# Edge records stored 128 rows at a time over more stages; the softmax's shift diagonal on ScalarE

**Profile.** One profiled execution on the slowest core, in us unless ns is written; L12 is line 12 of the kernel. 1 busy time (PEld: TensorE's weight loads), 2 busy tenths in 40 slices (PEclk: granted clock), 3 DMA queues, 4 the chain that ended last, 5 costly groups with the idle time before them and its releaser, 6 DMA issues. The chain is left out here.

```text
span 5687.7 us, 102374 instructions
## 1 busy us (share of the span) xinstructions
PE 4306.7 (76%) x38854; PEld 2883.3 (51%) x38854; DVE 3070.5 (54%) x6010; ACT 1797.7 (32%) x4764; POOL 4052.0 (71%) x3669
## 2 busy tenths in 40 slices
PE   1940899954888888846777777748867599999997
PEld 1940788842555555532222222236656366666665
DVE  4940899933666666622222222269911277777775
ACT  0000444432444444421111111112200255555553
POOL 0587799967777777757777777638865477777774
PEclk9975899967999999975555555558888599999998
DMA  2201244334555555532222232223377222222222
GB/s 71 34 5 33 100 143 155 138 89 112 136 139 138 138 138 137 137 54 53 53 60 58 53 65 53 51 74 115 104 272 300 47 59 60 69 59 65 64 60 58
DMA packets 339734, 532.45 MB, mean 94 GB/s; under 512 B 208656, under 2 KB 239438, under 8 KB 323096
## 3 DMA queue, kind: packets, MB, share of 16 engines
q1 hardware_dynamic: 209353, 312.02, 17.1%
q0 software_dynamic: 128512, 213.37, 16.5%
q10 hardware_dynamic: 1386, 0.58, 0.0%
HBM read 413.06 MB, written 112.00 MB: 92 GB/s over the span
## 5 line engine op out<-in xcount | busy, mean ns | idle before, releaser
L216 POOL DMA_INDIRECT edge_rows<-edge_rec,slot x825 | 1013.9, 1229 | 359.4 <-issue 302.3
L3363 POOL DMA_INDIRECT slot_far<-far_rows,slot_rec x882 | 851.6, 966 | 326.6 <-issue 268.0
L2661 POOL DMA_INDIRECT one_src_rows<-one_rows,win_src x882 | 859.9, 975 | 275.6 <-issue 268.6
L2361 POOL DMA_INDIRECT head_src_rows<-head_rows,win_src x882 | 839.8, 952 | 272.1 <-issue 256.7
L3547 DVE TENSOR_TENSOR slot_z<-slot_ps_rep,slot_hid 128x384 f32<-128x384 f32 x1176 | 573.2, 549 | 301.3 <-PE slot_ps_rep L3406 301.3
L1900 PE MATMUL dense_ps_made<-dense_cell,dense_row 128*128 128x250 f32 x2500 | 548.5, 378 | 24.5 <-POOL dense_cell L1883 15.2
L2381 PE MATMUL head_ps_m<-ident,head_src_rows 128*128 128x128 f32 x1764 | 356.3, 288 | 227.8 <-DMA head_src_rows<-head_rows,win_src 225.4
L1900 PEld LDWEIGHTS dense_ps_made<-dense_cell,dense_row 128*128 128x128 f32 x2500 | 469.1, 190 | 103.8 <-ACT dense_full L1914 36.0
L2512 DVE TENSOR_TENSOR head_pos<-head_ps_m,head_small 128x384 f32<-128x384 f32 x588 | 300.3, 552 | 362.9 <-ACT head_small L2460 344.0
L3416 PE MATMUL slot_ps_y<-slot_z,w_z 128*64 128x192 f32 x4704 | 448.5, 333 | 0.7 <-ACT slot_i L3486 0.7
L2680 PE MATMUL one_ps_m<-ident,one_src_rows 128*128 128x128 f32 x294 | 139.9, 476 | 363.9 <-DMA one_src_rows<-one_rows,win_src 363.9
(11 more groups left out here) (357 smaller groups left out, 9356.8 us busy)
## 6 DMA issues: line engine op xcount, KB each, us to landing
gcn_share<-dense_ew SPq DMA_DIRECT2D x50, 1562.5 KB, 16.1
dense_ew<-dense_full SPq DMA_DIRECT2D x25, 1562.5 KB, 5.6
dense_rel<-dense_full SPq DMA_DIRECT2D x25, 1562.5 KB, 9.6
soft_share<-dense_rel SPq DMA_DIRECT2D x25, 1562.5 KB, 7.0
head_rel_b<-win_rel SPq DMA_DIRECT2D x98, 288.0 KB
one_rel_b<-win_rel SPq DMA_DIRECT2D x98, 288.0 KB, 3.5
head_src_rows<-head_rows,win_src POOLq DMA_INDIRECT x882
one_src_rows<-one_rows,win_src POOLq DMA_INDIRECT x882
```

What stands on the lines that cost most here:

```text
L216: pool.indirect_dma_start(self.edge_rows, bass.IndirectOffsetOnAxis(ap=self.slot[:, t:t + 1], axis=0), self.edge_rec[:, t, :], None, bound ...
L2361: pool.indirect_dma_start(src_rows[:, s, t, :], None, rows, bass.IndirectOffsetOnAxis(ap=core.win_src[:, w, t:t + 1], axis=0)).then_inc(ro ...
L2661: pool.indirect_dma_start(src_rows[:, s, t, :], None, core.one_rows[t % GROUPS % 2], bass.IndirectOffsetOnAxis(ap=core.win_src[:, w, t:t + ...
L3363: pool.indirect_dma_start(far[:, s, t, :], None, core.far_rows, bass.IndirectOffsetOnAxis(ap=rec[:, w % RECS, t, 0:1], axis=0)).then_inc(r ...
```

**Old kernel.**

| what | value |
|---|---|
| median of three runs | 5683.84 us (5679.61 to 5686.3) |
| profiled execution: its own time; its span | 5689.51 us; 5687.7 us |
| TensorE matmul busy | 4306.7 us, 76% |
| VectorE busy | 3070.5 us, 54% |
| ScalarE busy | 1797.7 us, 32% |
| GpSimd busy | 4052.0 us, 71% |
| granted TensorE clock, mean | 0.81 of full speed |
| records stored in `edge_slots` | from 179 us; 825 stores, the last at 4454 us |

**Task.**

```python
h = relu(layernorm(x)); x = x + L0(h)   # two attention convolutions, 4 heads and then 1
h = relu(layernorm(x)); x = x + L1(h)   # softmax over el[src] + er[dst] + rel_w[type], weighted sum
h = relu(layernorm(x)); x = x + L2(h)   # two rounds of weighted neighbour sums
h = relu(layernorm(x)); x = x + L3(h)   # a small network on every edge, summed by source node

def _L1_gnn_ref(nfeat, src, dst, etype, ...):
    e = el[src] + er[dst] + rel_w[etype]
    e_exp = jnp.exp(e - segment_max(e, dst)[dst])
    a = e_exp / segment_sum(e_exp, dst)[dst]
    return scatter_add(a[:, None] * nfeat[src], dst)

def _L3_gnn_ref(p, idx_i, idx_j, basis, ...):      # idx_i = src, idx_j = dst
    p1 = jnp.tanh(p @ pp_W + pp_b)
    h = (concat(p1[idx_i], p1[idx_j]) @ pi_W1 + pi_b1) @ pi_W2      # per edge, 64 x 8
    i1 = einsum('ecb,eb->ec', h.reshape(-1, 64, 8), basis)
    return p.at[idx_i].add(jnp.tanh(i1 @ ii_W + ii_b))
```

**Change tried.** The record tiles get 128 partitions. Partitions 96 to 127 are filled with zeros and places in spare rows behind the table before partitions 0 to 124 are written, so that the last three of each tile go to spare rows, and each store has 128 rows. The counts of stores in the stages change, and more stages get some: the batches of `edge_slots` 50 to 35 each, the records 25 to 15, the first table stage 85 to 75 with 8 in the norm ahead of it, the second table stage 45 to 35, a softmax chunk 5 to 4, the neighbour sums 130 to 135, and 8 to 12 in other small stages. The dense build keeps 1.5 a round. About 62 in place of 17 are left for `slot_uv`.

In the softmax the diagonal of the shift is made on ScalarE instead of VectorE, and the results of a chunk are taken out one chunk later.

```diff
-SOFT_PUTS = 5
+SPARE = P - 96
+SOFT_PUTS = 4
...
-        self.slot = sb("slot", [ET, TILES], I32)
-        self.edge_rec = sb("edge_rec", [ET, TILES, EDGE], I32)
+        self.slot = sb("slot", [P, TILES], I32)
+        self.edge_rec = sb("edge_rec", [P, TILES, EDGE], I32)
...
-        self.edge_rows = dram("edge_rows", [GWINS * GE, EDGE], I32)
+        self.edge_rows = dram("edge_rows", [GWINS * GE + SPARE * TILES, EDGE], I32)
...
-def normalise(core, tag, h_t):
+def normalise(core, tag, h_t, puts=0):
...
+            @block.gpsimd
+            def _(pool):
+                core.put_edges(pool, puts)
...
-                core.put_edges(pool, 25)
+                core.put_edges(pool, 15)
                 pool.wait_ge(lined, 16 * 10)
...
                 for c in range(NT + 2):
+                    if c < NT:
+                        act.wait_ge(shift_set, c + 1)
+                        if c >= 2:
+                            act.wait_ge(shift_wide, c - 1)
+                        act.activation(diag[:, c % 2, :], core.ident[0:ET, 0:ET], ACT.Copy, scale=shift[:, c % 2:c % 2 + 1]
+                                       ).then_inc(diag_set, 1)
...
+                    if c >= 2:
+                        v.wait_ge(diag_set, c - 1)
                     v.tensor_scalar(best[:, b], best[:, b], ends[:, c, 1:2], None, ALU.add).then_inc(based, 1)
...
-                    v.wait_ge(shift_set, c + 1)
-                    if c >= 2:
-                        v.wait_ge(shift_wide, c - 1)
-                    v.tensor_scalar(diag[:, c % 2, :], core.ident[0:ET, 0:ET], shift[:, b], None, ALU.mult
-                                    ).then_inc(diag_set, 1)
...
-                for c in range(NT + 4):
+                for c in range(NT + 5):
...
-                    if c >= 4:
-                        take_out(c - 4)
+                    if c >= 5:
+                        take_out(c - 5)
...
-                core.put_edges(pool, 130)
+                core.put_edges(pool, 135)
...
-        normalise(core, "norm1_win", h_t)
+        normalise(core, "norm1_win", h_t, 8)
...
-                    lambda pool: core.put_edges(pool, 85))
+                    lambda pool: core.put_edges(pool, 75))
...
-                    lambda pool: core.put_edges(pool, 45))
+                    lambda pool: core.put_edges(pool, 35))
...
-                        core.put_edges(pool, 50)
+                        core.put_edges(pool, 35)
...
+                act.wait_ge(spare_set, 2)
+                act.copy(core.edge_rec[0:ET, :, 0:1], dst_t[:, :].unsqueeze(2)).then_inc(laid, 1)
...
+                v.memset(core.edge_rec[96:P, :, :], 0).then_inc(spare_set, 1)
+                for n in range(0, TILES, P):
+                    v.tensor_scalar(spare[96:P, n:min(n + P, TILES)], core.iota_row[96:P, 0:min(P, TILES - n)], float(SPARE),
+                                    float(GWINS * GE - 96 + SPARE * n), ALU.mult, ALU.add).then_inc(spared, 1)
+                v.wait_ge(spared, -(-TILES // P))
+                v.tensor_scalar(core.slot[96:P, :], spare[96:P, :], core.iota_col[96:P, 0:1], None, ALU.add
+                                ).then_inc(spare_set, 1)
```

More of the change, by code:

```diff
@@ L216, in put_edges @@
             pool.indirect_dma_start(self.edge_rows, bass.IndirectOffsetOnAxis(ap=self.slot[:, t:t + 1], axis=0),
-                                    self.edge_rec[:, t, :], None, bounds_check=GWINS * GE - 1, oob_is_err=True
+                                    self.edge_rec[:, t, :], None, bounds_check=GWINS * GE + SPARE * TILES - 1, oob_is_err=True
                                     ).then_inc(self.put[self.put_sofar % COPIES], 16)
@@ L2256, in _ @@
                                             ).then_inc(got, 16)
+                core.put_edges(pool, 9)
             @block.vector
@@ L2830, in finish_heads, with _ @@
         with nc.Block() as block:
+            @block.gpsimd
+            def _(pool):
+                core.put_edges(pool, 8)
             @block.tensor
@@ L2981, in layers @@
     with nc.sbuf_tensor(f"h_t3_{win}", [D, N], F32) as h_t:
-        normalise(core, f"norm3_{win}", h_t)
+        normalise(core, f"norm3_{win}", h_t, 12 if dense else 0)
         if dense:
@@ L2995, in layers @@
             finish_narrow(core, f"fin3_{win}", acc, "mean, edges", None)
-    normalise(core, f"norm4_{win}", None)
+    normalise(core, f"norm4_{win}", None, 8 if dense else 0)
     with nc.sbuf_tensor(f"gcn_{win}", [ET, NT, D], F32) as g:
@@ L3013, in layers @@
     with nc.sbuf_tensor(f"h_t5_{win}", [D, N], F32) as h_t:
-        normalise(core, f"norm5_{win}", h_t)
+        normalise(core, f"norm5_{win}", h_t, 12 if dense else 0)
         if dense:
@@ L3058, in edge_slots @@
         blank = st.sb("blank", [P, GTILES, EDGE])
+        spare = st.sb("spare", [P, TILES])
         at = st.sb("at", [ET, TILES])
@@ L3070, in edge_slots @@
         run = [st.bank(f"run{i}")[0:ET, 0:COLS] for i in range(2)]
-        src_in, raw_in, blank_set, cleared, step, hot_set, counted, ranked, moved, slotted, laid = (
-            st.sem(n) for n in ("src_in", "raw_in", "blank_set", "cleared", "step", "hot_set", "counted", "ranked",
+        spare_set, spared, src_in, raw_in, blank_set, cleared, step, hot_set, counted, ranked, moved, slotted, laid = (
+            st.sem(n) for n in ("spare_set", "spared", "src_in", "raw_in", "blank_set", "cleared", "step", "hot_set", "counted", "ranked",
                                 "moved", "slotted", "laid"))
-        edge_f = core.edge_rec[:, :, :].bitcast(F32)
+        edge_f = core.edge_rec[0:ET, :, :].bitcast(F32)
         with nc.Block() as block:
@@ L3104, in _ @@
                 act.wait_ge(raw_in, 32)
-                act.copy(core.edge_rec[:, :, 0:1], dst_t[:, :].unsqueeze(2)).then_inc(laid, 1)
+                act.wait_ge(spare_set, 2)
+                act.copy(core.edge_rec[0:ET, :, 0:1], dst_t[:, :].unsqueeze(2)).then_inc(laid, 1)
                 act.copy(edge_f[:, :, 2:EDGE], raw[:, :].rearrange("p (t b) -> p t b", b=NBASIS)).then_inc(laid, 1)
@@ L3156, in _ @@
                 v.wait_ge(step, 2)
+                v.wait_ge(spare_set, 2)
                 v.scalar_tensor_tensor(edge_f[:, :, 1], own[:, :], -float(GW), src_t[:, :], ALU.mult, ALU.add
@@ L3187, in _ @@
                             v.wait_ge(step, n + 1)
-                            last = v.tensor_scalar(core.slot[:, ts], rank[:, ts], float(GWINS * GE - 1), None, ALU.min)
+                            last = v.tensor_scalar(core.slot[0:ET, ts], rank[:, ts], float(GWINS * GE - 1), None, ALU.min)
                             last.then_inc(step, 1)
```

**Forecast.** GpSimd's record stores were taken to bound the edge layout's end and the softmax chunk; minus 122, 15, 12, 18, 45 and 5, plus 4, sum to minus 213, about 5472 us, range 5430 to 5545.

**After the run.** The kernel now needs 2.8% less time.

The change made the kernel faster: 5521.2 us (median; 5519.75 to 5522.95) against 5682.98 us, ratio 0.9715 with a 95% interval of 0.9701 to 0.973, that is 162 us less. The profiled execution after has a span of 5521.1 us.

What follows compares the result with a forecast made beforehand.

Steps and rivals of the forecast that it cites:

- the stages that had no term of their own: Other stages of the kernel, lumped together in the forecast: minus 5 us.
- GpSimd alone ended the edge layout: Edge layout before the change: VectorE and TensorE stop near 351 us, GpSimd stores alone until about 483.
- a 128-row store costs about 1.28 us: Record stores on GpSimd: 128 rows expected at 0.96 + 0.30 = 1.26 us, against 1.52 us at 125 rows.
- Records: Records stage: waits behind 15 stores in place of 25, minus 15 us (19 at most).
- dense build: Dense build: 1.5 stores in each of 125 rounds, VectorE and TensorE nearly as full, minus 12 us.
- first table: First table stage: sheds 35 us of stores, of which about 18 us are exposed.
- pair table: Pair table at the end: 62 stores for 17, 78 us for 26, GpSimd idled about 58: plus 4 us.
- Had the stores stayed as long as at 125 rows: Whole kernel: if stores stay at 1.52 us, about 5545 us.
- the edge layout, -99 us where -122 were forecast: Edge layout: 200 stores become 140, 176 us in place of 304, ending with VectorE near 360: minus 122 us.
- the softmax, -28.8 us where -45 were forecast: Softmax: GpSimd's 13.8 us a chunk become 11.2, TensorE takes over; 25 x 1.8 = minus 45 us.
- The fear that the longer loop would put 9 us into every chunk: Softmax: loop VectorE, ScalarE, TensorE, VectorE adds about 9 us a chunk, plus 222 there, 5738 us; slower given 0.02.
- TensorE would then hold the chunk at about 12 us: Softmax after the change: TensorE's 11.7 us a chunk, with small products about 12, sets the pace.

**Why the prediction was right on the whole, and wrong in the softmax.**

**The cause.** The kernel became 162 us faster, 5682.98 to 5521.2. Three things carry it. The largest is that 60 stores left the edge layout, where GpSimd alone ended the stage: with 128-row stores and the old counts that stage takes 288.0 us, with the new counts 206.1 us, 82 us less. Over the whole kernel the new counts are worth about 77 us; that is a difference (162 less the two parts that follow), for the counts were not run alone. The record stores became shorter, 1.23 to 1.04 us in the mean: with 125-row stores put back and all else as after, 56 us were lost again (ratio 0.9813 in place of 0.9715), and with 128-row stores alone the kernel before gained 57 us (0.9899). The softmax's body (diagonal and later taking out) is worth 28 us: with it put back the ratio was 0.9764.

The prediction was 5472 us, 213 us less, and 5430 to 5545 as its range. The time lies in the range, 49 us above the forecast. Of what is missing 23 us are the edge layout's and 16 us the softmax's; the stages that had no term of their own cost some 11 us more than they were given, although the neighbour sums gave back 16 us that nobody had forecast, which is luck.

**Right: GpSimd alone ended the edge layout, and a 128-row store costs about 1.28 us.** The prediction took 1.26 us from the 128-row gathers (0.95 us and 0.30 us of issue); the traces show 0.98 and 0.30 wherever nothing disturbs a store. Records (-19.0 us, forecast -15), dense build (-11.7, -12), first table (-18.4, -18) and pair table (+5.1, +4) came within 4 us of their terms. Had the stores stayed as long as at 125 rows, the prediction put 5545 us; with 125-row stores put back the ratio of 0.9813 makes it 5577 us, because the other gains were smaller than forecast.

**Mis-sized: the edge layout, -99 us where -122 were forecast.** The prediction let 140 stores at 1.26 us, 176 us, end with VectorE near 360 us. The size of a store in this stage is the step that failed. VectorE was done at 353 us, but the stores ended at 384 us. Over the time in which VectorE compares they took 1.17 us in the mean, and 0.30 us of issue. The timeline of GpSimd after, over the end of a batch (start us, us), shows it:

```profile
start us, us, engine line op out<-in xcount [idle before <-releaser]
...
264.51 1.19 POOL L217 DMA_INDIRECT edge_rows<-edge_rec,slot  x1 [0.30 <-issue]
266.00 0.98 POOL L217 DMA_INDIRECT edge_rows<-edge_rec,slot  x1 [0.30 <-issue]
...
268.58 0.98 POOL L217 DMA_INDIRECT edge_rows<-edge_rec,slot  x1 [0.30 <-issue]
269.86 1.11 POOL L217 DMA_INDIRECT edge_rows<-edge_rec,slot  x1 [0.30 <-issue]
```

A store takes 0.98 us where VectorE pauses between batches and 1.19 us where it compares two operands that both lie in SBUF (the on-chip memory that holds the tiles; PSUM is the one into which TensorE's products go here). With one of them moved to PSUM the stores took 0.98 us, the layout 20.9 us less, and the kernel had a ratio of 0.968 in place of 0.9715: this is the reason, shown by a run. The Trainium skill, SBUF — State Buffer, section Who interferes with whom, says that a VectorE instruction with two SBUF inputs contends with a GpSimd instruction that reads SBUF; the trace agrees for these stores (1.17 against 0.98 us). The same section, speaking of DMAs issued from GpSimd, infers that `tensor_tensor` does not stall them; here it did, and the measurement decides. Beside these comparisons of 0.46 us the 125-row stores of the kernel before were not slowed (1.22 us beside them and alone); why was not tried. Beside longer operations they are: with 125-row stores put back single ones took up to 3.04 us in the norms.

**Wrong: the softmax, -28.8 us where -45 were forecast, and for another reason.** The prediction said that GpSimd's product and five stores, 13.8 us, set the chunk's 14 us, that four shorter stores would free it, and that TensorE would then hold it at 12 us. The step that failed is the first: GpSimd was nearly full, but its stores were not what held the chunk. That the softmax gained at all is owed to the two moves of its body, to which the prediction gave no price. From first to last of the 25 products:

| diagonal made on, from | results taken out | stores a chunk | us | a chunk (/24) |
|---|---|---|---|---|
| VectorE, SBUF (before) | early | 5 of 125 rows | 337.5 | 14.06 |
| VectorE, SBUF | early | 5 of 128 rows | 337.4 | 14.06 |
| VectorE, SBUF | early | 4 of 128 rows | 337.3 | 14.05 |
| ScalarE, SBUF | early | 4 of 128 rows | 324.1 | 13.50 |
| VectorE, PSUM | late | 4 of 128 rows | 309.7 | 12.90 |
| ScalarE, SBUF (after) | late | 4 of 128 rows | 308.7 | 12.86 |
| ScalarE, SBUF | late | 4 of 125 rows | 308.7 | 12.86 |

In the body as before neither shorter nor fewer stores move anything; in the body as after longer ones do not either. What set the pace before is a ring, a chain of waits whose end starts the next chunk: GpSimd's product holds up VectorE's diagonal, then come the spread on TensorE, the taking out, the adding of the shift (3.4 us), the exponential (2.8 us), and the next product. The 1.88 us that the diagonal took in the mean, which the prediction counted as VectorE's work, were mostly a wait: with the body as before the diagonal ended 0.08 us after the product did (in one chunk), and with the identity read from PSUM it took 0.35 us. The shortest from SBUF took 0.29 us. The Trainium skill, SBUF — State Buffer, in the same section, says that a `tensor_scalar` can, under conditions on its operands, enter modes that take the port pair which VectorE shares with GpSimd, and that then the one that comes second is blocked until the other's instruction is done; the trace agrees with that (1.78 to 1.88 us against 0.35 us from PSUM). The second piece of the ring was the taking out, which stood between shift and adding and waited there for TensorE; one chunk later it costs nothing there, 15.4 us in all (324.1 to 308.7). The fear that the longer loop would put 9 us into every chunk did not come true. A small sign of the ring stood in the rows: GpSimd's product, said to be the limit, still waited for ScalarE 5.4 us in 21 chunks.

The forecast that TensorE would then hold the chunk at about 12 us was short by 0.9. TensorE is busy 234.87 of 250 us after, about 12.1 us a chunk; most of the rest, 12.8 us, it waits for VectorE's maxima, while VectorE waits 1.4 us a chunk for TensorE's spread. This reading is from the trace alone.

**Not seen: the neighbour sums, -15.8 us.** The prediction had no term for them. Their loads fill the DMA engines (97% before, 98% after), and they ran faster, 417 GB/s in place of 383: the 128-row stores beside them hinder them less, which two runs show. With 125-row stores put back the stage took 217.9 us, with them alone changed in the kernel before 202.6 us, against 217.3 before and 201.5 after. The traces of the stores alone show how a store is carried, first before, then after:

```profile
DMA packets 1888, 0.36 MB, mean 4 GB/s; under 512 B 1593, under 2 KB 1888, under 8 KB 1888
...
q0 software_dynamic: 1888, 0.36, 9.2%
```

```profile
DMA packets 611, 0.10 MB, mean 4 GB/s; under 512 B 611, under 2 KB 611, under 8 KB 611
...
q0 software_dynamic: 611, 0.10, 3.3%
```

Of a 125-row store five packets in 32 are over 512 B (295 of 1888; they are 1000 B, 25 rows each, and eleven more have 100 B), of a 128-row store none (16 have 320 B, 8 rows each), and the share of the DMA engines falls from 9.2% to 3.3% at a store every 1.5 and 1.3 us. That this larger share is what hinders the loads is likely, but no run shows it apart from the number of rows. The Trainium skill, DMA: Bandwidth & Descriptors, section Why a DMA increments its semaphore by 16 and not by 1, says that a transfer goes over the largest number of engines up to 16 that divides the outer sizes of both its sides, which by this rule makes 5 for 125 and 16 for 128; the packets that carry whole rows agree, 5 of 25 rows and 16 of 8.

**Small losses, +14.5 us in all.** New stores in the norm ahead of the softmax (+5.0), in the next norm's stretch (+2.2), in the edge windows (+2.2) and more stores in `slot_uv` (+5.1) made these stretches longer; with 125-row stores put back each grew by another 2 to 10 us, so the stores count there. The attention passes took 10.2 us more in the profiled execution after, 7 us of it between the first and the last gather of the first pass, whose gathers took 960 ns in place of 952. Nothing was changed in them; the six variants show 2408 to 2420 us for these passes, and the reason stays open.

**What to carry to other kernels.**

A sum of one engine's work that comes near the pace of a loop does not show that it sets it: look whether that engine still waits, and which small operation in the ring is far dearer than its size (here 1.88 us in the mean for 125 x 125). Beside GpSimd, let VectorE read one operand from PSUM: it freed the stores (1.17 to 0.98 us) in one stage and the diagonal (1.88 to 0.35 us) in another. Give an indirect DMA 128 rows rather than 125, with rows to spare, and price it also by what else moves on the DMA engines at that time (16 us here).

**What the runs showed of the hardware that was not expected.**

- A 125-row store cost neighbouring loads more than a 128-row store: 50 loads of 1562.5 KB were issued over 203.3 us beside the one and 185.5 us beside the other.
- A GpSimd product of 6.8 us held a VectorE operation that took 0.29 us at its shortest until the product was done (2.48 us in one chunk) when both its ends lay in SBUF; read from PSUM the same operation took 0.35 us beside the product.
- Indirect stores of 128 rows took 1.19 us beside VectorE's two-operand comparisons in SBUF and 0.98 us where nothing disturbed them. Beside VectorE operations of 1.8 us on two SBUF operands, in the norms and at the end of the second attention pass, single ones took up to 2.67 us.
